# Reordering the last attention steps and the tail of a fused attention and small-network kernel

**Trace summary.** The page is one execution under the profiler, slowest core; times in us unless marked ns, Lnnn a source line. Parts: engine busy times, 40 slices in busy tenths (PEclk is TensorE's granted clock), DMA queues, the critical chain, the costliest instruction groups (busy, mean ns, idle before and its releaser), DMA issues.

```text
span 340.5 us, 4889 instructions; the slowest of 8 cores (337.6 to 340.5 us)
## 1 busy us (share of the span) xinstructions
PE 321.4 (94%) x1685; PEld 258.3 (76%) x1685; DVE 257.4 (76%) x510; ACT 222.6 (65%) x408; POOL 130.3 (38%) x126
## 2 busy tenths in 40 slices
PE   7999999999998999999999999989999999898992
PEld 6787877787877888888888788768888877555572
DVE  1686758878788588887978788899887897986542
ACT  1567446777776677696876778977665575464551
POOL 0241223344642554563563434666544341033000
PEclk9999999999999999999999999999999999999996
DMA  6920033012421313303301422384000000000014
GB/s 166 321 84 19 0 94 93 0 39 55 123 47 47 77 51 93 94 31 92 94 0 37 112 84 80 92 203 140 1 0 2 0 2 0 1 2 0 32 73 145
DMA packets 12313, 22.37 MB, mean 66 GB/s; under 512 B 1280, under 2 KB 3456, under 8 KB 12160
## 3 DMA queue, kind: packets, MB, share of 16 engines
q1 hardware_dynamic: 12288, 22.05, 23.8%
HBM read 9.46 MB, written 2.10 MB: 34 GB/s over the span
## 4 chain that ended last, share of the span: by engine, by line
PE 74%; DVE 11%; ACT 9%; DMA 3%; issue 2%; SPq 0%; ACTq 0%
PE pT L555 14%; PE pO L570 8%; PE pJ L527 8%; PE pO L571 8%; PE pS L544 7%; PE pS L545 7%; PE pJ L602 5%; PE pv L727 4%; DVE PL L1019 2%; PE pq L527 2%; DMA KHL<-KHL 2%; ACT OB L821 2%; DMA consts<-in_consts 1%; DVE OT L1003 1%; DVE OT L1002 1%
## 5 line engine op out<-in xcount | busy, mean ns | idle before, releaser
L448 POOL TENSOR_SCALAR PR<-PR,rinv 128x1024 f32<-128x1024 f32 x64 | 72.1, 1126 | 112.3 <-DVE rinv L993 112.0
L1019 DVE TENSOR_TENSOR PL<-pT,PH 128x512 fp32r<-128x512 f32 x128 | 82.2, 684 | 26.0 <-ACT PH L843 25.2
L843 ACT ACTIVATE PH<-pT 128x512 fp32r<-128x512 f32 x128 | 69.7, 597 | 44.0 <-PE pT L555 43.7
L989 DVE TENSOR_REDUCE nmax<-pS 128x1 f32<-128x1024 f32 x64 | 77.9, 1218 | 10.2 <-PE pS L545 9.9
L812 ACT ACTIVATE PR<-pS,nmax 128x1024 f32<-128x1024 f32 x64 | 71.6, 1118 | 2.8 <-DVE nmax L989 2.4
L555 PE MATMUL pT<-consts,PR 128*128 128x128 f32 x512 | 67.3, 274 | 4.4 <-DVE PL L1019 3.8
L555 PEld LDWEIGHTS pT<-consts,PR 128*128 128x128 f32 x512 | 58.8, 141 | 15.2 <-issue 6.2
L570 PE MATMUL pO<-PH,VS 128*128 128x512 f32 x128 | 51.8, 405 | 1.7 <-DVE PL L1019 1.7
L544 PE MATMUL pS<-KHL,QS 128*128 128x512 f32 x128 | 50.7, 396 | 0.2 <-DMA KHL<-KHL 0.2
L571 PE MATMUL pO<-PL,VS 128*128 128x512 f32 x128 | 50.4, 394 | 0.0
L545 PE MATMUL pS<-KHL,QS 128*128 128x512 f32 x128 | 50.3, 393 | 0.0
(11 more groups left out here) (190 smaller groups left out, 440.5 us busy)
## 6 DMA issues: line engine op xcount, KB each, us to landing
KHL<-HL SPq DMA_DIRECT2D x22, 256.0 KB, 3.6
QS<-HL SPq DMA_DIRECT2D x22, 128.0 KB, 3.1
X<-in_x_tokens SPq DMA_DIRECT2D x4, 512.0 KB, 9.4
raw_q<-in_wqk SPq DMA_DIRECT2D x8, 256.0 KB, 3.6
raw_wv<-in_wv SPq DMA_DIRECT2D x2, 512.0 KB, 8.2
KHL<-KHL SPq DMA_DIRECT2D x2, 512.0 KB, 4.9
raw_image<-in_wo SPq DMA_DIRECT2D x1, 1024.0 KB, 6.8
X<-in_x SPq DMA_DIRECT2D x2, 512.0 KB, 7.4
```

Source lines behind the costliest of these rows:

```text
L448: pool.tensor_scalar(PR[g % 2][:, :], PR[g % 2][:, :], M["rinv"][:, g:g + 1], 1.0, ALU.mult, ALU.mult)\
L843: act.activation(PH[ck % 2][:, 4 * half:4 * half + 4, (g % 4) * P:(g % 4 + 1) * P], pT[half][:, :].rearrange("p (k n) -> p k n", k=4), ACT ...
L989: dve.tensor_reduce(nmax[:, g:g + 1], pS[g % 2][:, :], AX.X, ALU.max, negate=True).then_inc(S["a_max"], 1)
L1019: dve.tensor_tensor(PL[ck % 2][:, ks, qs], pT[half][:, :].rearrange("p (k n) -> p k n", k=4), f32(PH[ck % 2][:, ks, qs]), ALU.subtract).th ...
```

**Timings so far.**

- time, three runs: 342.31, 350.06, 350.51 us
- profiled execution's own time: 342.31 us
- span of its slowest core: 340.5 us
- spans of the eight cores: 337.6 to 340.5 us
- busy in the span: PE, DVE, ACT, POOL: 94%, 76%, 65%, 38%
- chain that ended last: PE, DVE, ACT, DMA: 74%, 11%, 9%, 3%

**Reference program.**

```python
# per image: x is 512 channels x 1024 positions (tokens)
# attention: 8 heads of 64, over 1024 tokens
xs = ln_c(x).reshape(N, C, S).transpose(0, 2, 1)
q, k, v = (heads(xs @ W.T + b) for W, b in ((Wq, bq), (Wk, bk), (Wv, bv)))
attn = softmax(einsum('nhqd,nhkd->nhqk', q, k) / sqrt(64), axis=3)
out = einsum('nhql,nhld->nhqd', attn, v).reshape(N, S, C)   # no transpose of heads: rows mix
x = x + (out @ Wo.T + bo).reshape(N, C, H, W)
# token network on t = x by token, layer norm over channels
z = ln_t(t)
x_ge = nibbles(z)                          # two positions of 160 features, few not zero
y_add, y_sub = (three_layers_relu(x_ge, W, b) for W, b in ((Wa, ba), (Ws, bs)))   # 160 x 160 each
y = where(m_add, y_add, where(m_sub, y_sub, x_ge))
t = t + z + one_hots(clip(round(y[..., 0:2, 100]), 0, 15)) + carry(y[..., 1, 101] > 0.5)   # into channels 128 to 160
```

**Patch.**

- The lists of pieces are reordered: output-projection halves O10 and O11 run in step 60, O12 and O13 after the turn of step 63; unit 5 goes to step 61; in the tail U6 and U7, the first second-layer tail I0, and VectorE's work of the second layer move among their neighbours.
- Chunk 15's values go to the bank ph2 (part of a scores bank) instead of pO. Chunk 14's output (pO) is copied whole to SBUF by ScalarE (OB and OTOP) and added into OT by GpSimd, which also takes the low part of pair 7.
- The third layer's last 512 columns are computed by token: twelve matmuls of 128 stationary rows and 8 moving columns that write pl, in place of three of 512 columns, a copy to YF and four of the eight transposes of Y1.
- R7 is turned back in two banks and copied in halves by ScalarE and VectorE; the last store waits for both.
- At step 16 the projection runs after the turn, and at step 47 the chunk's output is taken after the copies.

```diff
@@ -228,21 +230,26 @@
     "tensor": {49: "O0", 50: "O1", 51: "O2", 52: "O3", 53: "O4", 54: "O5", 55: "O6", 56: "O7", 57: "O8", 58: "O9",
-        60: "O10", 61: "O11", 62: "O12"},
-    "scalar": {44: "H0", 45: "o0", 46: "o1 o2", 47: "o3", 48: "H1", 50: "H2", 52: "H3", 54: "H4", 59: "H5", 60: "H6", 62: "K0"},
+        60: "O10 O11", 63: "O12 O13"},
+    "scalar": {44: "H0", 45: "o0", 46: "o1", 47: "o2", 48: "H1 o3", 50: "H2", 52: "H3", 54: "H4", 59: "H5", 60: "H6"},
     "vector": {45: "H0", 48: "H1 l3", 50: "H2 O0", 51: "U0", 52: "H3 O1", 53: "U1", 54: "H4 O2", 55: "U2", 56: "O3",
-        57: "U3", 58: "O4", 59: "H5 U4", 60: "H6", 61: "G0 O5", 62: "U5 S0 K0"},
-    "gpsimd": {9: "W4", 11: "v4", 17: "W5", 19: "v5", 24: "W6", 26: "v6", 32: "W7", 34: "v7", 46: "l0", 49: "l1 l2",
-        50: "x0", 52: "x1", 53: "x2", 54: "x3", 55: "x4", 57: "x5", 59: "x6", 60: "x7", 61: "F0"},
+        57: "U3", 58: "O4", 59: "H5 U4", 60: "H6 G0 O5", 62: "S0 K0"},
+    "gpsimd": {9: "W4", 11: "v4", 17: "W5", 19: "v5", 24: "W6", 26: "v6", 32: "W7", 34: "v7", 46: "l0", 48: "l1 l2",
+        50: "x0", 52: "x1", 53: "x2", 54: "x3", 55: "x4", 57: "x5", 59: "x6", 60: "x7", 61: "F0", 63: "X14 H7"},
 }
-MIDDLE = {51: "U0", 53: "U1", 55: "U2", 57: "U3", 59: "U4", 62: "U5"}
+MIDDLE = {
+    "tensor": {51: "U0", 53: "U1", 55: "U2", 57: "U3", 59: "U4", 61: "U5"},
+    "scalar": {51: "U0", 53: "U1", 55: "U2", 57: "U3", 59: "U4", 61: "U5", 63: "X14 K0"},
+    "vector": {61: "U5"},
+}
+COPIES_FIRST = (47,)
 BACK = {
-    "tensor": """O13 X0 U6 F0 F1 E0 E1 E2 O14 O15 E3 E4 U7 I0 E5 J0 I1 J1 F2 F3 L0 E6 E7 L1 E8 R0 E9 E10 I2
-        E11 R1 J2 Y0 I3 J3 R2 L2 R3 R4 R5 L3 Y1 R6 R7""",
-    "scalar": """H7 c0 X0 F0 H8 F1 U6 E0 E1 E2 E3 E4 U7 K1 E5 c1 i0 J0 i1 J1 F2 F3 L0 E6 E7 L1 E8
-        R0 E9 E10 E11 i2 J2 R1 i3 R2 J3 L2 R3 R4 R5 L3 R6 R7""",
-    "vector": """H7 O6 c0 C0 X0 H8 U6 E0 E1 E2 O7 E3 U7 S1 E4 K1 c1 E5 i0 C1 J0 i1 J1 E6 E7 E8 E9 E10 i2
-        E11 J2 Y0 i3 J3 Y1""",
+    "tensor": """X0 F0 F1 U6 E0 E1 E2 O14 O15 E3 E4 I0 U7 E5 J0 I1 J1 F2 F3 L0 E6 E7 L1 E8 R0 E9 E10 I2
+        E11 R1 J2 Y0 I3 J3 R2 L2 R3 R4 R5 Y1 L3 R6 R7""",
+    "scalar": """c0 H7 X15 F0 F1 H8 U6 E0 E1 E2 E3 E4 i0 E5 U7 K1 J0 c1 i1 J1 F2 F3 L0 E6 E7 L1 E8
+        R0 E9 E10 E11 i2 J2 R1 i3 R2 J3 L2 R3 R4 R5 R6 R7""",
+    "vector": """c0 C0 O6 X15 H8 U6 E0 E1 E2 O7 E3 E4 i0 U7 S1 E5 K1 J0 c1 C1 i1 J1 E6 E7 E8 E9 E10 i2
+        E11 J2 Y0 i3 J3 Y1 R7""",
     "gpsimd": """S0 S1""",
...
@@ -464,6 +473,22 @@
             pool.tensor_tensor(xs, xs, M["bo_all"][:, :], ALU.add).then_inc(S["b_bias"], 1)
+        elif kind == "X":
+
+            pool.wait_ge(S["a_otop"], 1)
+            pool.wait_ge(S["a_obot"], g + 1)
+            h, parity = chunk_of(g)
+            rows = slice(h * D, (h + 1) * D)
+            top, bottom = (b[:, :].rearrange("d (a j two) -> d two j a", j=CT, two=2) for b in (M["OTOP"], M["OB"][g % 2]))
+            pool.wait_ge(S["a_norm"], STEPS)
+            pool.tensor_tensor(OT[0:D, :, parity, rows], top[:, 0], bottom[:, 0], ALU.add).then_inc(S["a_half"], 1)
+            pool.wait_ge(S["a_half"], 1)
+            pool.tensor_tensor(OT[D:P, :, parity, rows], top[:, 1], bottom[:, 1], ALU.add).then_inc(S["a_o"], 1)
+        elif kind == "H":
+            here, there = pair_rows(OHL, OT, g)
+            pool.wait_ge(S["a_o"], 2 * HEADS - 1)
+            pool.wait_ge(S["b_ohi"], g + 1)
+            pool.tensor_tensor(here[1], there, f32(here[0]), ALU.subtract).then_inc(S["b_olo_pool"], 1)
         elif kind == "F":
...
@@ -498,6 +523,11 @@
     return B[("pJ", "pJ", "pJ", "pJ", "pJ", "pJ", "py", "pr")[u]]
+
+
+def output_bank(B, ck):
+
+    return B["ph2" if ck == NCH * HEADS - 1 else "pO"]
...
@@ -561,14 +591,15 @@
                 pe.wait_ge(S["f_vlo"], ST)
-            else:
+            elif ck < NCH * HEADS - 1:
                 pe.wait_ge(S["a_o"], ck)
+        bank = output_bank(B, ck)
         for kb in range(first, last):
             v = VS[:, kb, h, :]
-            pe.matmul(pO[:, :], v, PH[ck % 2][:, kb, :], start=(kb == 0), stop=False)
-            mm = pe.matmul(pO[:, :], v, PL[ck % 2][:, kb, :], start=False, stop=(kb == ST - 1))
+            pe.matmul(bank[:, :], v, PH[ck % 2][:, kb, :], start=(kb == 0), stop=False)
+            mm = pe.matmul(bank[:, :], v, PL[ck % 2][:, kb, :], start=False, stop=(kb == ST - 1))
         if last == ST:
...
@@ -586,7 +617,9 @@
         if first == 0:
-            pe.wait_ge(S["b_olo"], u + 1 if u < 7 else 9)
+            pe.wait_ge(S["b_olo"], u + 1)
+            if u == 7:
+                pe.wait_ge(S["b_olo_pool"], 1)
             if u == 0:
...
@@ -604,7 +637,7 @@
     def projection_first(g):
-        return g % 4 == 0 and projection(g) is not None
+        return g % 4 == 0 and g != 16 and projection(g) is not None
...
@@ -625,6 +658,8 @@
             pe.wait_ge(S["ffn"], 3)
+        if q == 0 and m == 2:
+            pe.wait_ge(S["a_o"], 2 * HEADS)
         if q > 0:
...
@@ -668,6 +703,17 @@
         pe.matmul(py[:, :], W2S[:, 0, :], H2L[q % 2][:, :], start=False, stop=True).then_inc(S["b_l2"], 1)
+
+    def third_layer_by_token(q):
+        pe.wait_ge(S["b_tail2lo"], q + 1)
+        for z, w, ready in ((H2T, 1, None), (H2H, 0, "b_h2hi"), (H2L, 0, "b_h2lo")):
+            if ready:
+                pe.wait_ge(S[ready], q + 1)
+            for k in range(HALF):
+                at = 8 * (HALF * q + k)
+                mm = pe.matmul(pl[:, at:at + 8], z[q % 2][:, k * P:(k + 1) * P], W2S[:, w, 0:8],
+                               start=(z is H2T and k == 0), stop=(z is H2L and k == HALF - 1))
+        mm.then_inc(S["b_yt"], 1)
...
@@ -790,9 +838,14 @@
                 pe.wait_ge(S["b_out"], min(n, 4))
+            if n == 7:
+                pe.wait_ge(S["b_out"], 5)
             for k in range(HALF):
                 s = half * HALF + k
-                mm = pe.transpose(channel_bank(B, n)[:, k * P:(k + 1) * P], token_tile(M, s)[:, t, :], ident)
+                bank = ph[0] if n == 7 and k >= 2 else channel_bank(B, n)
+                mm = pe.transpose(bank[:, k * P:(k + 1) * P], token_tile(M, s)[:, t, :], ident)
+                if n == 7 and k == 1:
+                    mm.then_inc(S["b_back"], 1)
             mm.then_inc(S["b_back"], 1)
...
@@ -818,13 +871,13 @@
             act.wait_ge(S["a_o"], ck - 1)
-        act.activation(OB[ck % 2][:, :], pO[D:P, :], ACT.Identity, bias=b_v[D:P, h:h + 1])\
+        act.activation(OB[ck % 2][:, :], output_bank(B, ck)[D:P, :], ACT.Identity, bias=b_v[D:P, h:h + 1])\
            .then_inc(S["a_obot"], 1)
             exp(g + 1)
-        if finished(g) is not None:
+        if finished(g) is not None and g not in COPIES_FIRST and g < STEPS - 1:
             bottom(finished(g))
...
@@ -842,6 +895,8 @@
                            pT[half][:, :].rearrange("p (k n) -> p k n", k=4), ACT.Copy).then_inc(S["a_hi"], 1)
+        if g in COPIES_FIRST:
+            bottom(finished(g))
         if copying(g):
...
@@ -921,7 +976,10 @@
         elif kind == "X":
-            bottom(2 * HEADS - 1)
+            bottom(n)
+            if n == 2 * HEADS - 2:
+                act.wait_ge(S["a_tr"], 2 * (STEPS - 1))
+                act.activation(M["OTOP"][:, :], pO[0:D, :], ACT.Copy).then_inc(S["a_otop"], 1)
         elif kind == "H":
...
@@ -964,7 +1022,8 @@
             act.wait_ge(S["b_back"], n + 1)
-            act.activation(half_image(M, t, half), channel_bank(B, n)[:, :], ACT.Copy)\
+            cs = slice(0, 2 * P if n == 7 else 4 * P)
+            act.activation(half_image(M, t, half)[:, cs], channel_bank(B, n)[:, cs], ACT.Copy)\
                .then_inc(S["b_out"], 1)
...
@@ -1018,6 +1077,8 @@
                               f32(PH[ck % 2][:, ks, qs]), ALU.subtract).then_inc(S["a_lo"], 1)
+        if g in COPIES_FIRST:
+            head_output(finished(g))
...
@@ -1121,7 +1182,7 @@
         sl, js = slice(half * HALF, (half + 1) * HALF), slice(half * ST, (half + 1) * ST)
-        dve.wait_ge(S["b_yt"], half + 1)
+        dve.wait_ge(S["b_yt"], 3 if half else 1)
...
@@ -1248,6 +1309,10 @@
             results(n)
+        elif kind == "R":
+            t, half = R_ORDER[n]
+            dve.wait_ge(S["b_back"], n + 2)
+            dve.tensor_copy(half_image(M, t, half)[:, 2 * P:4 * P], ph[0][:, 2 * P:4 * P]).then_inc(S["b_out_right"], 1)
         elif kind == "E":
```

More of the change, by code:

```diff
@@ L53 @@
     "a_proj", "a_proj_out", "a_proj_hi", "a_proj_lo", "a_qk",
-    "b_bias", "b_ohi", "b_olo", "b_y", "b_res", "b_tok", "b_copy", "b_stat", "b_aggr", "b_var", "b_root",
+    "b_bias", "b_ohi", "b_olo", "b_olo_pool", "a_otop", "a_half", "b_y", "b_res", "b_tok", "b_copy", "b_stat", "b_aggr", "b_var", "b_root",
     "b_vec", "b_sel", "b_scale",
     "b_zero", "b_feat", "b_ft", "b_ftc", "b_l0", "b_h1hi", "b_h1lo", "b_l1tail", "b_l1", "b_tail2hi", "b_tail2lo",
-    "b_h2hi", "b_h2lo", "b_l2", "b_yf", "b_yt", "b_add", "b_back", "b_out", "b_store",
```

(18 more changed lines are left out.)

**Estimate beforehand.** The prediction took TensorE as the bound and added up the idle removed: 1.2 + 1.5 + 0.6 + 0.2 + 0.3 = 3.8 us off the profiled 342.31 us. It forecast 338.5 us, between 336 and 347.

**Effect.** Faster: a run takes 1.3% less time than it did.

The changed kernel takes 337.8 us (median of 12 runs, 336.77 to 339.22). The ratio to the kernel before is 0.9872, with a 95% interval of 0.9845 to 0.9898: 1.3% less, or 4.4 us of 342.3.

The account below looks back on a forecast made before the run.

Parts of the forecast that it names:

- TensorE is the bound, so count the idle that goes: Last 65 us: TensorE's matmuls stand back to back, one per 0.23 us, so a reordering can win only the idle before them.
- The tail: Between the last output tile and the second features: waits of 0.6, 0.8 and 0.4 us filled, later U7 costing 0.3; gain 1.5 us.
- Steps 16 and 47: The order changes at these two early steps: they may give 0.3 us more.
- Steps 60 to 63: Last value product's 1.7 us wait filled by two output-projection halves, about 0.5 us of new waits: gain 1.2 us.
- From the last values to the low half of the last output tile: After the last value product: the way through ScalarE and VectorE keeps its length, gain 0.
- The third layer by token: At the end: YF's last copy (0.59 us) and half the transposes go, twelve small matmuls replace three; net gain 0.6 us.
- The split last copy: At the very end: splitting the last copy of 0.60 us over two engines gives 0.2 us.
- The strongest way to end slower: ScalarE's added copy and root delay the last softmax copies, U7 delays the second features: some 5 us of new waits, 344 us.
- The allowance up to 347 us: Whole kernel: the range's upper end allows for the earlier kernel's three times, as far apart as 342.31 and 350.51 us.

**Why the prediction was near in its total and wrong in its parts.**

The main cause of the 1.3% is three reorderings that fill waits of TensorE without touching its work: step 16's projection behind the turn, the moves of steps 46 to 49, and the tail's order around U7 and the second layer. Put into the old kernel by themselves, with nothing of steps 59 to 63, they gave a ratio of 0.9911 (a 95% interval of 0.9878 to 0.9944), and everything else of the change without them gave 0.9978 (0.9952 to 1.0003, so that this rest is not clear of noise in the whole time). The prediction had their share at 1.8 us of 3.8, and they brought 3.2 of the 4.0 us that can be placed on the cores' timelines.

- *TensorE is the bound, so count the idle that goes.* Right. TensorE's busy time went from 321.4 to 320.5 us while the span of the slowest core fell by 5.1 us.
- *The tail: the second-layer tail in the wait before U7, VectorE's second-layer low ahead of the second features, 1.5 us.* Right: 1.53 us in the changed kernel, 1.53 us with this order alone in the old kernel. Waits of 0.8, 0.6 and 0.4 us went. The lateness of U7 cost a wait of 0.6 us, where 0.3 us was foreseen; the removed and the new waits alone give 1.2 us, and the other 0.3 us were not taken apart.
- *Steps 16 and 47, put at 0.3 us together.* This is the term that failed most: 0.95 + 0.75 = 1.7 us. The prediction read TensorE's waits only from 262 us on and gave these two a guess. The same view of earlier stretches shows the waits: 1.1 us for ScalarE's copy QK at 110 us, and 1.6 us for VectorE's low parts at 223 us. Both lie far ahead of the last seven or eight slices, in which the change was said to act. With step 16's projection moved behind the turn, and nothing else, the old kernel took 0.95 us less from step 16 to step 30; with the moves of steps 46 to 49 alone it took 0.74 us less from step 46 to step 56.
- *Steps 60 to 63, put at 1.2 us: the wait of 1.7 us filled, about 0.5 us of new waits.* Only 0.37 us came. New waits for VectorE's low parts ahead of the last two turns, 0.5 and 0.1 us, are about what was foreseen, but the last values still wait 0.5 us, which was not. The step that failed is that chunk 14's output costs nothing once it is on GpSimd. GpSimd's two adds (1.09 and 1.12 us) run beside VectorE's normalisation of the statistics and stop two of its operations, which last 0.70 and 0.96 us where they took 0.16 each. The low parts of step 63 stand behind them. With the adds held back until that normalisation was done, the distance from step 62 to the last values fell from 17.94 to 17.20 us, 1.1 us below the 18.31 of the kernel before: close to the 1.2 foreseen, though 0.14 us of it went again on the way to the last output tile. The Trainium skill states on the page "SBUF — State Buffer", in the section "SBUF: two separate sides", that VectorE and GpSimd share one pair of ports, held for a whole instruction by whichever came first, and VectorE asks for it when both its inputs are in SBUF (against a GpSimd operation that reads SBUF) or in a two-port mode. The trace agrees: the two stopped operations have both inputs in SBUF and end within 0.03 us of GpSimd's adds.
- *From the last values to the low half of the last output tile: 0.* Right, 3.40 and 3.44 us.
- *The third layer by token, 0.6 us.* The mechanism is right and the size is not: 0.27 us. The prediction's own terms do not add up to 0.6 us: the copy (0.59) and half of the transposes (0.33) go, twelve matmuls at a quarter of 0.42 us come for three of 0.23 us (1.26 - 0.69 = 0.57), and 0.35 us is left. From its first matmul to the first operation on the results the new end takes 329.26 - 327.38 = 1.88 us, the old one 333.21 - 330.87 = 2.34 us, but the new one starts 0.2 us later behind VectorE's last low part. The twelve small matmuls take 1.43 us on the chain that ended last, not those 1.26 us.
- *The split last copy, 0.2 us.* Right: 0.19 us at either clock.
- *The strongest way to end slower, ScalarE's extra copy and the root ahead of the last copies and U7 too late.* TensorE's waits in these two places are 0.5 us (through GpSimd) and 0.6 us, and not 5.

So the sum, 3.8 us against 4.0 us placed and 4.4 us by the ratio, was near by luck: a term too large by 0.8 us and one too large by 0.3 stood against one too small by 1.4. The forecast of 338.5 us (measured: 337.8) rested on a profile that was read in too short a stretch. The allowance up to 347 us for the spread of the old kernel's times was too wide: all 12 runs lay within 336.77 and 339.22 us.

The end of the changed kernel, core 1:

```profile
327.38 0.41 PE L827 MATMUL pl<-consts,YF 8*128 8x8 f32 x4
327.72 0.52 PEld L714 LDWEIGHTS pl<-W2S,H2T 128*128 128x128 f32 x4
...
328.16 0.53 PEld L714 LDWEIGHTS pl<-W2S,H2H 128*128 128x128 f32 x4
...
328.61 0.53 PEld L714 LDWEIGHTS pl<-W2S,H2L 128*128 128x128 f32 x4
...
329.26 0.22 DVE L1188 TENSOR_TENSOR YM<-pl,mask 128x64 f32<-128x64 f32 x1 [2.24 <-PE pl L714]
...
331.76 0.38 ACT L1026 ACTIVATE raw_image<-pr 128x256 f32<-128x256 f32 x1 [1.39 <-PE pr L846]
331.98 0.42 DVE L1315 COPY raw_image<-ph 128x256 f32<-128x256 f32 x1 [0.77 <-PE ph L846]
```

Four weight loads of 128 columns take 0.52 to 0.53 us here. The two halves of the last copy, on ScalarE and VectorE, overlap for 0.16 us, since VectorE's half waits for the second two transposes; one copy of 0.60 us stood there before.

**What to carry to other kernels.**

When one engine is the bound, list its waits over the whole span and match every line of a diff to one of them: an order change of one step can be worth as much as a new mechanism (0.95 us here for one condition). Work moved to GpSimd is not free for VectorE: look at what VectorE does beside it, and if an operation whose inputs are all in SBUF stands there on the critical path, place GpSimd's work next to operations that read PSUM instead.

**What the runs showed of the hardware beyond that.**

- A GpSimd operation that reads SBUF stops even a VectorE operation of four columns until it ends: 0.70 and 0.96 us for 0.16, on all eight cores within 0.02 us.
- VectorE operations with one input tensor, in SBUF, were stopped too: two scalings of 128x112 took 1.00 us in the changed kernel, beside GpSimd's low part of pair 7, and 1.37 us with the adds held back, where they took 0.58 us before.
- GpSimd's add of 64x256, whose inputs are read in steps of 8 elements (32 bytes), took 1.09 to 1.17 us, hardly less than its subtraction of 128x512 elements in order (1.29 us); VectorE took 0.60 to 0.63 us for the same 64x256 before, with one input in PSUM.
- The two early reorderings, the tail's and the rest of the change did not disturb each other: each distance kept its new length to within 0.05 us in every combination, while the stretches between them stayed as they were to within 0.1 us.
